# Graph attention layer on eight cores: a later request for the adjacency, the mean's column read behind later scaling, and weights made directly behind the exponential

### What is the reference?

```python
h = jnp.maximum(_layernorm(x, axis=-1), 0.0)
...
        logx = logmap0(x, c)
        Wx = logx[:, 1:] @ W_gcn
        tmp = jnp.concatenate([jnp.zeros((N, 1), x.dtype), Wx], axis=1)
        fun7 = proj(expmap0(tmp, c), c)
        h_in = logmap0(fun7, c)
        h = h_in @ W_att
        F_ = h.shape[1]
        e = h @ a_att[:F_] + (h @ a_att[F_:]).T
        att = jnp.where(adj > 0, e, MASK_FILL)
        att = jax.nn.softmax(att, axis=1)
        h_prime = att @ h
        emb = jax.nn.elu(h_prime)
        emb = proj(emb, c)
        out = expmap0(jax.nn.sigmoid(logmap0(emb, c)), c)
...
    x = x + _L0_gnn_ref(h, adj, 1, L0_gnn_W_gcn, L0_gnn_W_att, L0_gnn_a_att)
```

### Which lines change?

The adjacency is asked for when group 4 of `x` has landed, not group 1. ScalarE's square of the weights moves from behind `corrections(3)` to behind `weights_of(0)`, and TensorE's product of it to ahead of `high_part(0)`. `mean_row` becomes two parts; ScalarE runs `corrections(5)` and `corrections(6)` between them, and TensorE's second sum and the product behind it change places. VectorE makes `w` and `whi` ahead of `iq`'s two parts, and the second `columns` chain is dealt out among the masks from `masks_of(1)` on.

```diff
-ADJ_AFTER = 1
+ADJ_AFTER = 4
...
+            def weights_squares():
+                act.wait_ge(w_in, 16)
+                act.activation(wsq_junk[:, :], wg_s[:, 1:1 + PROBES], ACT.Square, accum_out=wsq[:, :]).then_inc(wsq_ready, 1)
...
-            def mean_row(turn):
+            def mean_column(turn):
                 act.wait_ge(mean_made, turn + 1)
                 act.activation(mcol_junk[:, :], pMean, ACT.Copy, accum_out=mcol[:, :]).then_inc(mcol_ready, 1)
+
+            def mean_row(turn):
                 act.wait_ge(mW_made, turn + 1)
...
             weights_of(0)
+            weights_squares()
             squares(5)
             high(6)
             keep_zT(5)
+            squares(6)
             high(7)
-            squares(6)
+            corrections(0)
             keep_zT(6)
...
             logarithms(1)
-            corrections(0)
+            corrections(1)
             weights_of(1)
-            for g in range(1, SPLIT):
-                corrections(g)
-            act.wait_ge(w_in, 16)
-            act.activation(wsq_junk[:, :], wg_s[:, 1:1 + PROBES], ACT.Square, accum_out=wsq[:, :]).then_inc(wsq_ready, 1)
+            corrections(2)
+            corrections(3)
...
             corrections(4)
+            mean_column(0)
+            corrections(5)
+            corrections(6)
             mean_row(0)
-            for g in range(SPLIT + 1, GROUPS):
-                corrections(g)
+            corrections(7)
...
-
-                chain.start(dve.tensor_copy(zhi[:, q, 0], iq[:, q]))
-                yield
-                chain.end()
-                dve.tensor_tensor(zlo[:, q, 0], iq[:, q], zhi[:, q, 0], ALU.subtract).then_inc(iq_ready, 1)
-                yield
                 dve.wait_ge(p_ready, b + 1)
                 chain.start(dve.scalar_tensor_tensor(w[:, q], pp[:, q], W_SCALE, c[:, q], ALU.mult, ALU.mult))
                 yield
                 chain.end()
                 dve.tensor_copy(whi[:, q], w[:, q]).then_inc(w_ready, 1)
+                yield
+
+                chain.start(dve.tensor_copy(zhi[:, q, 0], iq[:, q]))
+                yield
+                chain.end()
+                dve.tensor_tensor(zlo[:, q, 0], iq[:, q], zhi[:, q, 0], ALU.subtract).then_inc(iq_ready, 1)
                 yield
...
-            run(masks_of(1))
-            run(masks_of(2), second)
-            run(masks_of(3), second, second)
+            run(masks_of(1), islice(second, 2))
+            run(masks_of(2), islice(second, 3))
+            run(masks_of(3), islice(second, 4))
+            some(second, 1)
             corrections(0)
+            some(second, 4)
+            run(masks_of(4), second)
             for _ in second:
                 pass
-            run(masks_of(4))
             corrections(1)
-            run(masks_of(5))
+            run(masks_of(5), checks)
...
             transposes(5)
+            pe.wait_ge(wsq_ready, 1)
+            pe.matmul(pWsq, ones[:, :], wsq[:, :], start=True, stop=True).then_inc(wsq_made, 1)
             high_part(0)
...
             low_part(0, 1)
-            pe.wait_ge(wsq_ready, 1)
-            pe.matmul(pWsq, ones[:, :], wsq[:, :], start=True, stop=True).then_inc(wsq_made, 1)
             high_part(4)
-            low_part(1, 2)
             pe.wait_ge(c_split, 2)
             for n in range(SPLIT, GROUPS):
                 last = sum_of_all(n)
             last.then_inc(mean_made, 1)
+            low_part(1, 2)
+            high_part(5)
             low_part(2, 3)
-            high_part(5)
-            mean_products(0)
             low_part(3, 4)
             high_part(6)
+            mean_products(0)
             low_part(4, 5)
```

More of the change, by code:

```diff
@@ L403, in _ @@
                 act.activation(logit, logit, ACT.Exp).then_inc(gen_weights, 1)
+                mean_column(1)
                 mean_row(1)
```

### What did one profiled run look like?

One profiled execution on the slowest core, in us unless ns is written; L12 is line 12 of the kernel. 1 busy time (PEld: TensorE's weight loads), 2 busy tenths in 40 slices (PEclk: granted clock), 3 DMA queues, 4 the chain that ended last, 5 costly groups with the idle time before them and its releaser, 6 DMA issues.

```text
span 66.0 us, 1070 instructions; the slowest of 8 cores (62.9 to 66.0 us)
## 1 busy us (share of the span) xinstructions
PE 34.9 (53%) x290; PEld 20.7 (31%) x290; DVE 45.2 (68%) x211; ACT 40.7 (62%) x144; POOL 11.3 (17%) x32
## 2 busy tenths in 40 slices
PE   0001486837176249989963499999997800000000
PEld 0001275625153223963310235534553600000000
DVE  0099599999982999999999998006903298244820
ACT  2409789999993693989789960159704333890100
POOL 4239930000040000000120000028000000506000
PEclk9999999999999999999999955999999996555555
DMA  0899999999999999999997000000000000000040
GB/s 0 241 153 252 277 302 154 192 203 190 168 190 184 164 166 169 146 174 181 186 159 139 2 10 0 0 0 0 5 0 0 0 0 0 0 10 10 5 148 16
DMA packets 2889, 6.92 MB, mean 105 GB/s; under 512 B 320, under 2 KB 832, under 8 KB 2880
## 3 DMA queue, kind: packets, MB, share of 16 engines
q0 software_dynamic: 1152, 4.19, 39.1%
q1 hardware_dynamic: 1584, 2.49, 14.2%
q10 hardware_dynamic: 144, 0.13, 0.6%
HBM read 10.75 MB, written 0.26 MB: 167 GB/s over the span
## 4 chain that ended last, share of the span: by engine, by line
DVE 29%; DMA 25%; PE 23%; issue 8%; SPq 5%; POOL 3%; ACT 1%; POOLq 1%; DVEq 0%; ACTq 0%
DMA sb_xs<-x 25%; PE bank L803 17%; DVE sb_arena L561 8%; SPq L204 4%; DVE sb_arena L442 3%; DVE sb_z L423 2%; PE bank L895 2%; DVE sb_e L678 2%; POOL sb_invl L256 2%; PE bank L900 1%; PE bank L808 1%; DVE sb_res L718 1%; DVE sb_pairs L417 1%; POOL sb_nn L258 1%; DVE sb_zpairs L430 1%
## 5 line engine op out<-in xcount | busy, mean ns | idle before, releaser
L789 PE MATMUL bank<-sb_id,sb_arena 128*128 128x128 f16 x64 | 8.1, 310 | 9.3 <-DVE sb_arena L442 9.2
L803 PE MATMUL bank<-sb_arena 128*128 128x512 f16 x32 | 10.4, 453 | 1.1 <-DVE sb_arena L561 1.0
L561 DVE TENSOR_SCALAR sb_arena<-sb_raw,sb_whi 128x512 f16<-128x512 bf16 x32 | 10.3, 350 | 0.1
L417 DVE BATCH_NORM_STATS2 sb_pairs<-sb_xs 128x6 f32<-128x256 f32 x16 | 6.4, 420 | 5.4 <-DMA sb_xs<-x 5.4
L322 ACT ACTIVATE sb_zlo<-sb_arena,sb_delta 128x128 f16<-128x128 f16 x32 | 9.7, 386 | 0.0
L789 PEld LDWEIGHTS bank<-sb_id,sb_arena 128*128 128x128 f16 x64 | 6.4, 142 | 9.7 <-issue 6.3
L803 PE MATMUL bank<-sb_arena,sb_zlo 128*128 128x512 f16 x32 | 8.8, 411 | 0.3 <-DVE sb_zlo L566 0.3
L295 ACT ACTIVATE sb_arena<-sb_z 128x127 f32<-128x127 f32 x28 | 8.2, 293 | 0.0
L289 ACT ACTIVATE sb_zT<-bank 128x1024 f16<-128x1024 f16 x8 | 8.1, 1008 | 0.2 <-PE bank L789 0.2
L423 DVE TENSOR_SCALAR sb_z<-sb_xs,sb_pairs 128x128 f32<-128x128 f32 x32 | 7.8, 281 | 0.0
L283 ACT ACTIVATE sb_arena<-sb_z 128x512 f16<-128x512 f32 x8 | 5.0, 624 | 4.3 <-DVE sb_z L423 4.3
(11 more groups left out here) (131 smaller groups left out, 53.7 us busy)
## 6 DMA issues: line engine op xcount, KB each, us to landing
sb_raw<-adj POOLq DMA_DIRECT2D x8, 512.0 KB, 19.9
sb_xs<-x SPq DMA_DIRECT2D x7, 256.0 KB, 6.7
sb_w_all<-weights SPq DMA_DIRECT2D x1, 257.0 KB, 6.3
out<-sb_res SPq DMA_DIRECT2D x2, 128.0 KB, 2.3
sb_xs<-x ACTq DMA_DIRECT2D x1, 128.0 KB, 2.7
sb_xs<-x SPq DMA_DIRECT2D x1, 128.0 KB, 2.5
```

Of the source, the lines that this page charges most:

```text
L417: dve.bn_stats(pairs[:, k, :], pair(xs, k, 0)).then_inc(stats_ready, 1)
L561: dve.tensor_scalar(mask[:, t, :], raw[:, t, :], 0.0, whi[:, t:t + 1], ALU.is_gt, ALU.mult).then_inc(masks_ready, 1)
L789: last = pe.transpose(pZT[g % 2][:, n * P:(n + 1) * P], split[:, g * GT + k, half, :], id16[:, :])
L803: return pe.matmul(pAgg[:, :], features, edges, start=start, stop=stop)
```

### How long did it take before?

| | |
|---|---|
| time, median of 3 runs | 67.78 us (67.18 to 68.33) |
| time of the profiled execution | 67.83 us |
| span of its slowest core (core 4) | 66.0 us |
| spans of cores 0 to 7 | 63.2, 64.5, 65.0, 64.4, 66.0, 64.6, 62.9, 63.2 us |
| granted clock of cores 0 to 7 | 0.907, 0.893, 0.893, 0.908, 0.890, 0.894, 0.909, 0.917 |
| busy: TensorE, VectorE, ScalarE, GpSimd | 34.9, 45.2, 40.7, 11.3 us |
| share of the chain that ended last | VectorE 29%, DMA 25%, TensorE 23% |
| issue to landing, median | adjacency 19.9 us (8 of 512 KB), x 6.7 us (7 of 256 KB) |

### Faster or slower?

Faster: a run takes 4.8% less time than it did.

The changed kernel takes 64.28 us (median of 4 runs, 63.91 to 64.57) against 67.58 us for the kernel before (4 runs now, 67.18 to 68.33). The ratio is 0.9523, with a 95% interval of 0.9405 to 0.9642: faster by 4.8%, or 3.2 us of 67.58.

The account below looks back on a forecast made before the run. VectorE was taken to bound the kernel until about 41 us, then TensorE's queue of 512-column products until the epilogue. The terms 1.4 + 1.6 + 0.6 = 3.6 us, taken from 67.8 us, gave 64.2 us, range 62.3 to 66.4 us.

Parts of the forecast that it names:

- VectorE's wait for the last group of x: Before the first exponential's bias, negD: a later adjacency request lands x earlier; counted 1.4 us, on the slowest core alone.
- TensorE's stall: 2.05 us before the product of the weights' squares; moved forward, the wait goes and masks pace the rest; counted 1.6 us.
- the clock that falls behind it: Clock granted at 0.69 for five microseconds behind TensorE's stall; about 1.3 us at stake, half counted, 0.6 us in the sum.
- The strongest rival: Adjacency ends near 40 us, later masks wait, TensorE idles, its clock falls: 68.5 us; slower by over 2% had 0.04.
- VectorE's wait of 4.19 us for a correction: Correction held by ScalarE behind the mean; overlaps TensorE's queue, counts only in letting it drain sooner; given nothing.
- the order of the first weight and its reciprocal: VectorE's order of w and iq: worth some 0.3 us for the first mask, left out of the sum.

Follow-up runs that it names:

- the first four experiments: Squares alone and later request alone in the kernel before; changed kernel with early request, and with squares put back: ratios 0.9564, 1.0001, 0.9564, 0.9883.

### Why was the prediction right, and where it was not?

The main cause of the gain, 67.58 to 64.28 us, is that TensorE no longer stands in front of a tiny product. Before, it waited 2.05 us for ScalarE's square of the weights, which stood behind three corrections in ScalarE's program. Moving this square and its product forward in both programs, and nothing else, gave a ratio of 0.9564, or 2.9 us; the whole change gave 0.9523. With them put back, the changed kernel kept a gain of only 1.2%.

The prediction added three terms: 1.4 us for VectorE's wait for the last group of x, 1.6 us for TensorE's stall, 0.6 us for the clock that falls behind it.

The gain that came has two parts, the second and third term, and both were forecast.

- **The idle time, forecast at 1.6 us: right.** The way from `low_part(0)` to `high_part(4)` shrank by 1.6 us on every core of the changed kernel (3.33 to 1.73), and by 1.76 us on most cores with the squares alone; 0.2 us came back in small waits behind (11.25 instead of 11.05 us to the sums' end), so 1.4 and 1.6 us were left. The argument that VectorE paces TensorE there was right too. With the squares alone the rest of the stall was a wait of 0.5 us for a mask, as forecast. In the changed kernel it was 0.7 us for the second part of `iq`, which the change had put behind `w` and `whi`: a small loss, where the prediction saw a gain of 0.3 us in this order and left it out.
- **The clock, forecast at 0.6 us, half of 1.3: right, a little small.** Behind the stall the granted clock was 0.57 to 0.61 from 37 to 41 us on four of eight cores, and these took 12.4 us to the end of the sums where the others took 11.05: 1.3 us on a core that falls. With the stall kept but filled by eight unused products no core fell, and the time was 0.83 us lower (0.43 to 1.22) than 66.88 us. That it is less than 1.3 us fits with the time being that of the slowest of eight cores, another of which is then the slowest; that reason is argued, not shown. Nor do the parts quite add up: 1.6 us of idle time and 0.8 us of clock make 2.4 of the 2.9 us, and the runs do not say where the rest lies (the clock's 1.3 us on a fallen core would fill it). The reason for halving, that the dip may come elsewhere, did not come about: no core of the changed kernel had a lowered clock before the sums' end. The Trainium skill, "TensorE: Matmul & The Clock Gate", section "What's actually happening", says that a hardware monitor sets the array's clock by how busy it has lately been; the filled stall agrees, with 1.00 on eight cores of eight where the empty one had four at 0.57 to 0.61.

The picture behind the terms, VectorE as the bound until about 41 us and TensorE's queue from there, was right but put the change of hands too late: from `high_part(4)` on, at 36 to 37.5 us, every core with a full clock took the same 11.05 us to the sums' end.

**What missed is the term for the last group of x, 1.4 us.** The prediction took from one core's wait of 1.40 us that the later request of the adjacency would save as much, and that the adjacency would end hardly later as the DMA engines stay full. With the later request alone the kernel before took 67.21 us against 67.21, ratio 1.0001 (0.9931 to 1.0070). Two things were wrong.

- The wait was that of a few cores. In the profiled execution VectorE stood for the last group of x on cores 0, 3 and 4 only, 0.35, 1.30 and 1.40 us. Core 4, the one that was read, had both this wait and the fallen clock, and a span of 66.0 us; core 2, with the fallen clock and no such wait, had 65.0 us. So without the wait that one execution would have been at most 1.0 us shorter, and in others a core with the fallen clock alone can set the time. With the late request alone the three cores with a fallen clock were again the slowest, 64.3 to 65.0 us against 62.9 to 63.6.
- The traffic was not merely put in another order on most cores. The requests began at 9.5 to 11.6 us instead of 4.4 to 5.7, some 6 us later where the prediction took 4. On the slowest core, where they began at 11.57 us and nearly all of x had landed, GpSimd took 4.50 us for the eight, the DMA share fell to 0.62 from 12 to 16 us, and the adjacency ended at about 41 us instead of 36. VectorE then waited 1.7 us for it, and TensorE 0.70 us for a mask behind it. On cores 0 and 6 alone, whose requests began at 9.53 and 9.79 us, it went as forecast: the engines stayed full, and the adjacency ended near 37 us. The Trainium skill, "DMA: Bandwidth & Descriptors", section "SWDGE vs HWDGE vs iDMA", says that each DMA engine serves the software queues (GpSimd's) and the hardware queues in turn. The trace agrees in that x is slowed where both are at work: of the seven 256 KB transfers of x the slowest took 16.5 us to land on core 4 of the kernel before, 8.7 us on core 2 of the changed one, where the adjacency was asked for later. On the eight cores the slowest took 10.4 to 16.5 us before and 7.3 to 8.7 us in the changed kernel.

The total was met all the same, 64.2 us forecast and 64.28 measured, and that is in part luck. The two parts of the stall, forecast at 2.2 us together, were worth 2.9; the term of 1.4 us was worth nothing that the runs can tell; and the kernel before came out at 67.58 us, not 67.8. The sum had one term too many and the others too small, and the two errors nearly cancelled.

**The strongest rival** was that the later adjacency would starve the masks and lower TensorE's clock again, for 68.5 us, a figure that was not added up from anything. Its first half came on part of the cores: on core 2 the adjacency ended 5 us later, and the masks waited. Its second half did not, as TensorE's queue was long enough to hide most of it, and waits of up to 0.70 us left the clock in full. On the slowest core the sums' end came 12.61 us behind `high_part(4)`, on core 4 11.78, on the other six 11.25 to 11.26, as on all eight when the changed kernel asked early: so the late request costs up to 1.4 us on a core, and it makes this core the slowest. It gives back on cores where x was late (with the early request one core of the changed kernel waited 1.88 us for the last group of x and was the slowest); in the time neither is seen (early request in the changed kernel: 0.9564, late: 0.9523, intervals that overlap).

**What was counted as nothing was worth nothing that could be measured.** VectorE's wait of 4.19 us for a correction that ScalarE held behind the mean, and the order of the first weight and its reciprocal, were left out of the sum. The changed kernel with the early request, in which both are changed, and the kernel before with the squares alone, in which neither is, have the same ratio, 0.9564, with intervals that leave room for some 0.7 us. The large wait fell as soon as the stall did: it was 4.1 to 4.2 us on the cores of the kernel before with a fallen clock and 2.8 us on the others, and 1.2 us on each core with the squares alone, as TensorE reached the mean sooner.

### What carries over to other kernels?

An engine that runs its program in order makes a tiny operation as dear as the longest thing ahead of its operand; look for a product of a microsecond's fraction with a wait of microseconds in front, and move its whole chain, on both engines, to where the operand can be had early. On TensorE the wait of 2 us cost twice here, once as idle time on all cores and once as a clock that fell on three or four of them, the slowest among these. A time that the slowest of eight cores sets meets such a fall more often than a single core does. Before a wait read on the slowest core goes into a sum, see whether the other cores have it too: the 2.05 us were on all eight, a wait of over 1 us for x on two, and only the first came off the time.

### What did the runs show of the hardware?

- An idle time of 2.0 us, nearly the same on all cores (1.94 to 2.05), was followed by a lowered clock on four of eight cores in one execution and on three in another; one of 1.3 to 1.5 us on one of eight. With the 2.0 us filled by eight products no core's clock fell. A fallen clock cost 1.3 to 1.4 us (1.6 us behind the shorter stall), and the program behind the stall was the same on the cores that fell and those that did not. What decides which core falls stays open.
- In the seven executions of the kernel before that ran beside the first four experiments the slowest core had a mean granted clock of 0.883 to 0.895 and a span of 64.8 to 65.7 us. In the profiled executions the cores whose clock fell had means of 0.890 to 0.897 and the others 0.894 to 0.922. The two overlap, so the mean over a span does not tell whether a core's clock fell in the middle; the window from 37 to 41 us does, 0.57 to 0.61 or 1.00.
- Eight requests of 512 KB took GpSimd 4.5 to 4.6 us, wherever they stood. Begun in the midst of x's traffic, they left the DMA engines full (1.00 to 1.05 from 12 to 16 us, kernel before); begun at 10.7 us or later, behind most of it, at 0.53 to 0.89 (changed kernel).
